# Return stage of a two-layer expert block: rows turned unscaled, the norm's scale applied in the add to x, and no meeting of engines ahead of the stage

### What is the reference?

```python
h = rmsnorm(x @ W_in.T, in_norm_w)
logits = h @ Wr.T
_, idx = jax.lax.top_k(logits + expert_bias, 2)
g_topk = jax.nn.softmax(jnp.take_along_axis(logits, idx, axis=-1), axis=-1)
gates = jnp.zeros_like(logits).at[jnp.arange(N)[:, None], idx].set(g_topk)
for e in range(8):                      # 8 experts, hidden width 512
    oe = rmsnorm(silu(h @ Wg[e].T) * (h @ Wu[e].T) @ Wd[e].T, enorm_w[e])
    out = out + gates[:, e:e + 1] * oe
s_hat = rmsnorm(out, out_norm_w) @ W_out.T
# outside: x = x + 0.5 * s_hat
```

### Which lines change?

The rows are turned on TensorE as `mix` leaves them; `scale_mix` is gone. The norm's scale, a value per token, is applied in `add_x`, which becomes four instructions of 128 columns with a scale per row; the factor 0.5 goes into the root (`4.0 / P` and `eps_four`, which is four times the epsilon), and the norm's weight is multiplied into `w_out` once, in layer 0. The lags are shorter: 2, 3 and 4 in place of 4, 5, 6 and 7. The logits of each token's two pairs are picked out on VectorE at the first slot tile of the expert stage (`logits_of_pairs`), so that the softmax works on 128 columns (pairs) in place of 512 (experts). The meeting between the expert and the return stage is taken out; SyncE waits for the scatters itself before it loads. Not shown: the renumbered stages, a column of its own for each trial of a table load, the declarations, and `eps_four`'s memset.

```diff
@@ -979,6 +981,7 @@
                 if layer == 0:
+                    dve.tensor_scalar(w_out[:, :], w_out[:, :], out_norm[:, 0:1], None, ALU.mult)
                     split_bias()
@@ -294,7 +295,8 @@
                 end_stage(sp, stage + 1)
-                end_stage(sp, stage + 2)
+                for u in range(4):
+                    sp.wait_ge(scattered[u], 4 * (layer + 1) * SLOT_TILES)
@@ -310,12 +312,12 @@
                 else:
-                    staggered(sp, GROUPS, BACK, [(0, load_back), (10, store_x)])
-                end_stage(sp, stage + 3)
+                    staggered(sp, GROUPS, BACK, [(0, load_back), (6, store_x)])
+                end_stage(sp, stage + 2)
             ffn(0, 2)
-            end_stage(sp, 6)
-            ffn(1, 7)
+            end_stage(sp, 5)
+            ffn(1, 6)
             sp.wait_ge(x_stored, 16 * GROUPS)
@@ -419,14 +421,13 @@
                 staggered(pe, SLOT_TILES, 4, [(0, turn_slots), (1, gate_and_up), (2, down)], before=read_experts)
-                end_stage(pe, stage + 2)
...
                 def turn_mix(i, u):
-                    pe.wait_ge(mix_scaled, off + i + 1)
+                    pe.wait_ge(mixed, off + i + 1)
                     wait(pe, mix_t_ready, off + i - 1)
                     for k in range(QUAD):
-                        last = pe.transpose(psum[:, u, k * P:(k + 1) * P], h[:, u, k, :], ident[:, :])
+                        last = pe.transpose(psum[:, u, k * P:(k + 1) * P], ln[:, u, k, :], ident[:, :])
                     last.then_inc(mix_turned, 1)
@@ -437,8 +438,8 @@
-                staggered(pe, GROUPS, 2, [(5, turn_mix), (6, product_out)])
-                end_stage(pe, stage + 3)
+                staggered(pe, GROUPS, 2, [(2, turn_mix), (3, product_out)])
+                end_stage(pe, stage + 2)
@@ -608,8 +613,7 @@
                 act_e.wait_ge(route_exp, 2 * layer + 1)
-                act_e.activation(gates[:, :, :], scratch[:, :, :], ACT.Exp).then_inc(route_exp, 1)
-                end_stage(act_e, stage + 2)
+                act_e.activation(pair_gate[:, :, :], sel[:, :, :], ACT.Exp).then_inc(route_exp, 1)
@@ -626,16 +630,16 @@
                     act_e.wait_ge(mix_sumsq, off + i + 1)
-                    act_e.activation(rms[:, u % 2, :], sumsq[:, u % 2, :], ACT.Sqrt, scale=1.0 / P, bias=eps_rms[:, 0:1]).then_inc(mix_rms_ready, 1)
+                    act_e.activation(rms[:, u % 2, :], sumsq[:, u % 2, :], ACT.Sqrt, scale=4.0 / P, bias=eps_four[:, 0:1]).then_inc(mix_rms_ready, 1)
...
                     wait(act_e, y_done, off + i - 1)
-                    act_e.activation(h_t[:, u % 2, :], psum[:, u % 2, :], ACT.Copy, scale=out_norm[:, 0:1]).then_inc(mix_t_ready, 1)
+                    act_e.activation(h_t[:, u % 2, :], psum[:, u % 2, :], ACT.Copy).then_inc(mix_t_ready, 1)
                 load_table(ACT.Sqrt)
-                staggered(act_e, GROUPS, BACK, [(5, keep_mix_t), (3, square_mix), (0, root_back)])
-                end_stage(act_e, stage + 3)
+                staggered(act_e, GROUPS, BACK, [(3, keep_mix_t), (2, square_mix), (0, root_back)])
+                end_stage(act_e, stage + 2)
@@ -740,9 +744,6 @@
                 staggered(pool, SLOT_TILES, 8, [(1, gather), (0, next_gathers), (SCATTER_LAG - 1, next_scatters), (SCATTER_LAG, scatter)])
-                for u in range(4):
-                    pool.wait_ge(scattered[u], 4 * (n0 + SLOT_TILES))
-                end_stage(pool, stage + 2)
@@ -752,7 +753,7 @@
                 staggered(pool, GROUPS, BACK, [(1, scale_first)])
-                end_stage(pool, stage + 3)
+                end_stage(pool, stage + 2)
@@ -998,7 +1001,21 @@
+                def logits_of_pairs():
+
+                    then(dve.tensor_tensor(scratch[:, :, :], slot_of[:, :, :], over_experts(pair_slot[:, 1, :]), ALU.is_equal))
+                    then(dve.tensor_tensor(picked[:, :, :], picked[:, :, :], scratch[:, :, :], ALU.subtract))
+                    dve.tensor_tensor(scratch[:, :, :], scratch[:, :, :], logits[:, :, :], ALU.mult)
+                    then(dve.tensor_tensor(picked[:, :, :], picked[:, :, :], logits[:, :, :], ALU.mult))
+                    dve.tensor_reduce(sel[:, 1, :], scratch[:, :, :], AX.X, ALU.add)
+                    then(dve.tensor_reduce(sel[:, 0, :], picked[:, :, :], AX.X, ALU.add))
+                    then(dve.tensor_tensor(per_token[:, 0, :], sel[:, 0, :], sel[:, 1, :], ALU.max))
+                    dve.tensor_tensor(sel[:, :, :], sel[:, :, :], per_token[:, 0:1, :].broadcast_to([P, TOP, TILES]),
+                                      ALU.subtract).then_inc(route_exp, 1)
+
                 def times_up(i, u):
+                    if isinstance(i, int) and i == 0:
+                        logits_of_pairs()
                     dve.wait_ge(silu_done, n0 + i + 1)
@@ -1011,24 +1028,10 @@
-                then(dve.tensor_scalar(scratch[:, :, :], picked[:, :, :], -1.0, 1e30, ALU.add, ALU.mult))
-                then(dve.tensor_tensor(scratch[:, :, :], scratch[:, :, :], logits[:, :, :], ALU.add))
-                then(dve.tensor_reduce(per_token[:, 0, :], scratch[:, :, :], AX.X, ALU.max))
-                dve.tensor_tensor(scratch[:, :, :], scratch[:, :, :], over_experts(per_token[:, 0, :]),
-                                  ALU.subtract).then_inc(route_exp, 1)
                 dve.wait_ge(route_exp, 2 * layer + 2)
-                then(dve.tensor_reduce(per_token[:, 0, :], gates[:, :, :], AX.X, ALU.add))
+                then(dve.tensor_tensor(per_token[:, 0, :], pair_gate[:, 0, :], pair_gate[:, 1, :], ALU.add))
                 then(dve.reciprocal(per_token[:, 1, :], per_token[:, 0, :]))
-                then(dve.tensor_tensor(gates[:, :, :], gates[:, :, :], over_experts(per_token[:, 1, :]), ALU.mult))
-                end_stage(dve, stage + 2)
-
...
-
-                then(dve.tensor_tensor(scratch[:, :, :], slot_of[:, :, :], over_experts(pair_slot[:, 1, :]), ALU.is_equal))
-                then(dve.tensor_tensor(scratch[:, :, :], scratch[:, :, :], gates[:, :, :], ALU.mult))
-                then(dve.tensor_reduce(pair_gate[:, 1, :], scratch[:, :, :], AX.X, ALU.add))
-                then(dve.tensor_tensor(scratch[:, :, :], gates[:, :, :], scratch[:, :, :], ALU.subtract))
-                then(dve.tensor_reduce(pair_gate[:, 0, :], scratch[:, :, :], AX.X, ALU.add))
+                then(dve.tensor_tensor(pair_gate[:, :, :], pair_gate[:, :, :], per_token[:, 1:2, :].broadcast_to([P, TOP, TILES]), ALU.mult))
@@ -1041,7 +1044,7 @@
                     dve.wait_ge(first_scaled, off + i + 1)
-                    wait(dve, mix_scaled, off + i - 1)
+                    wait(dve, mix_turned, off + i - 1)
                     wait(dve, mix_sumsq, off + i - 1)
@@ -1049,22 +1052,20 @@
-                def scale_mix(i, u):
+                def add_x(i, u):
+
...
                     dve.reciprocal(rrms[:, u % 2, :], rms[:, u % 2, :]).then_inc(mix_rrms, 1)
-                    wait(dve, mix_turned, off + i - 1)
                     dve.wait_ge(mix_rrms, off + i + 1)
-                    dve.tensor_tensor(h[:, u % 2, :, :], ln[:, u % 2, :, :],
-                                      rrms[:, u % 2, :].unsqueeze(2).broadcast_to([P, QUAD, P]), ALU.mult).then_inc(mix_scaled, 1)
-
-                def add_x(i, u):
                     dve.wait_ge(y_done, off + i + 1)
-                    xs = x[:, bass.ds(i * QUAD, QUAD), :].rearrange("p k m -> p (k m)")
-                    dve.scalar_tensor_tensor(out=xs, in0=psum[:, 2 + u % 2, :], scalar=0.5, in1=xs, op0=ALU.mult,
-                                             op1=ALU.add).then_inc(x_added, 1)
-
-                staggered(dve, GROUPS, BACK, [(4, scale_mix), (2, mix), (7, add_x), (1, scales)])
-                end_stage(dve, stage + 3)
+                    for k in range(QUAD):
+                        xs = x[:, bass.ds(i * QUAD + k, 1), :].rearrange("p a m -> p (a m)")
+                        last = dve.scalar_tensor_tensor(out=xs, in0=psum[:, 2 + u % 2, k * P:(k + 1) * P], scalar=rrms[:, u % 2, k:k + 1],
+                                                        in1=xs, op0=ALU.mult, op1=ALU.add)
+                    last.then_inc(x_added, 1)
+
+                staggered(dve, GROUPS, BACK, [(2, mix), (4, add_x), (1, scales)])
+                end_stage(dve, stage + 2)
```

More of the change, by code:

```diff
@@ L129, in build @@
         spare_row = sb("spare_row", [P, SLOT_TILES])
-        eps_ln, eps_rms, table_trial = sb("eps_ln", [P, 1]), sb("eps_rms", [P, 1]), sb("table_trial", [P, 1])
+        eps_ln, eps_rms, table_trial = sb("eps_ln", [P, 1]), sb("eps_rms", [P, 1]), sb("table_trial", [P, 16])
+        eps_four = sb("eps_four", [P, 1])
         logits = sb("logits", [P, TILES, EXPERTS])
-        gates = sb("gates", [P, TILES, EXPERTS])
+        sel = sb("sel", [P, TOP, TILES])
         picked = sb("picked", [P, TILES, EXPERTS])
@@ L496, in attention @@
                                                    (15, add_state), (18, read_state), (21, product_o)])
```

(22 more changed lines are left out.)

### Where does the old version spend its time?

The page is one execution under the profiler, slowest core; times in us unless marked ns, Lnnn a source line. Parts: engine busy times, 40 slices in busy tenths (PEclk is TensorE's granted clock), DMA queues, the critical chain, the costliest instruction groups (busy, mean ns, idle before and its releaser), DMA issues. The chain is left out here.

```text
span 1605.4 us, 35777 instructions
## 1 busy us (share of the span) xinstructions
PE 1293.8 (81%) x9368; PEld 1127.5 (70%) x9369; DVE 1028.7 (64%) x2892; ACT 866.9 (54%) x2779; POOL 935.7 (58%) x973
## 2 busy tenths in 40 slices
PE   5724999999999936888888766824999999999936
PEld 4712999999999825455555445812999999999925
DVE  4698444444444478699999997697444444444478
ACT  4645556555565555544444324745555555555555
POOL 4301677677767521798888655401677767767521
PEclk8855999999999957899999997955999999999967
DMA  7510111111111162000000000300111111111165
GB/s 179 179 51 10 44 45 45 45 45 46 44 42 48 37 164 55 1 2 0 0 0 0 1 1 20 86 1 9 43 47 45 45 45 45 46 42 48 37 161 164
DMA packets 83287, 78.88 MB, mean 49 GB/s; under 512 B 11425, under 2 KB 72481, under 8 KB 82849
## 3 DMA queue, kind: packets, MB, share of 16 engines
q1 hardware_dynamic: 65824, 42.04, 9.3%
q0 software_dynamic: 17408, 36.24, 7.8%
HBM read 47.28 MB, written 30.97 MB: 49 GB/s over the span
## 5 line engine op out<-in xcount | busy, mean ns | idle before, releaser
L1004 DVE TENSOR_TENSOR act_t<-silu,psum 128x512 f32<-128x512 f32 x272 | 187.0, 688 | 298.5 <-ACT silu L596 297.7
L738 POOL DMA_INDIRECT out_dram<-slot_out,scatter_now x272 | 270.0, 993 | 163.9 <-DVE slot_out L1009 77.7
L731 POOL DMA_INDIRECT slot_h<-h_dram,gather_now x272 | 271.5, 998 | 87.4 <-issue 70.2
L406 PE MATMUL psum<-slot_ht,ln 128*128 128x128 f32 x2176 | 300.1, 281 | 10.0 <-DVE ln L999 3.6
L409 PE MATMUL psum<-slot_ht,ln_t 128*128 128x128 f32 x2176 | 289.2, 276 | 0.0
L417 PE MATMUL psum<-w_down,act_t 128*128 x2176 | 287.6, 275 | 1.2 <-DVE act_t L1004 1.2
L406 PEld LDWEIGHTS psum<-slot_ht,ln 128*128 128x128 f32 x2176 | 266.6, 193 | 26.2 <-DVE ln L999 26.0
L409 PEld LDWEIGHTS psum<-slot_ht,ln_t 128*128 128x128 f32 x2176 | 266.7, 193 | 0.0
L417 PEld LDWEIGHTS psum<-w_down,act_t 128*128 128x128 f32 x2176 | 264.8, 192 | 1.6 <-issue 1.6
L596 ACT ACTIVATE silu<-psum 128x512 f32<-128x512 f32 x272 | 161.8, 595 | 171.7 <-PE psum L409 171.7
L999 DVE COPY ln<-w_gate 128x512 f32 x272 | 115.4, 425 | 129.4 <-PE psum L409 125.5
(11 more groups left out here) (182 smaller groups left out, 2178.2 us busy)
## 6 DMA issues: line engine op xcount, KB each, us to landing
wide<-out_dram SPq DMA_DIRECT2D x64, 264.0 KB, 3.2
h_dram<-h SPq DMA_DIRECT2D x32, 256.0 KB, 2.3
slot_h<-h_dram,gather_now POOLq DMA_INDIRECT x272, 2.5
out_dram<-slot_out,scatter_now POOLq DMA_INDIRECT x272, 2.3
out_x<-x SPq DMA_DIRECT2D x16, 256.0 KB, 3.0
w_gate<-in_wg SPq DMA_DIRECT2D x1, 2048.0 KB, 7.8
w_up<-in_wu SPq DMA_DIRECT2D x1, 2048.0 KB, 12.3
w_down<-in_wd SPq DMA_DIRECT2D x1, 2048.0 KB, 16.7
```

The costliest lines, as they stand in the source:

```text
L406: pe.matmul(psum[:, 1 + u % 2, c * P:(c + 1) * P], gate_now[:, u % 2, c * P:(c + 1) * P], slot_ht[:, u % 2, :], start=True, stop=True)
L731: pool.indirect_dma_start(out=slot_h[:, u % 4, :], out_offset=None, in_=h_dram[:, :], in_offset=bass.IndirectOffsetOnAxis(ap=gather_now[:, ...
L738: pool.indirect_dma_start(out=out_dram[:, :], out_offset=bass.IndirectOffsetOnAxis(ap=scatter_now[:, u:u + 1], axis=0), in_=slot_out[:, u ...
L1004: dve.tensor_tensor(act_t[:, u % 2, :], silu[:, u % 2, :], psum[:, 3 + u % 2, :], ALU.mult).then_inc(act_done, 1)
```

### How fast was the old version?

| | before |
|---|---|
| median of 3 runs | 1607.11 us (1606.3 to 1613.33) |
| profiled execution, its time | 1607.2 us |
| profiled execution, its span | 1605.4 us |
| TensorE matmul busy | 1293.8 us (81%) |
| TensorE weight load busy | 1127.5 us (70%) |
| VectorE busy | 1028.7 us (64%) |
| ScalarE busy | 866.9 us (54%) |
| GpSimd busy | 935.7 us (58%) |
| granted TensorE clock, mean | 0.893 |

### What did the forecast say?

VectorE was taken to set the return stage's pace. Per layer, 4.97 us won at the meeting less 1.1 us lost in the return stage, over two layers, made -7.7 us: 1599.4 us, range 1591 to 1606.

### What happened to the run time?

New time over old: 0.9943, so faster.

The changed kernel takes 1604.77 us (median of 20 runs, 1583.92 to 1609.12) against 1609.91 us for the kernel before (20 runs, 1603.89 to 1614.61). The ratio of the two is 0.9943, 95% interval 0.9917 to 0.997. The profiled execution took 1602.89 us, its span is 1601.0 us. Four of the 20 executions took 1584 to 1589 us and the other sixteen 1602 to 1609, and the ratio, which is taken over fast executions alone and leaves out the five slowest (1608 to 1609), gives 9 us where the medians differ by 5.

What follows compares the result with a forecast made beforehand.

Steps and rivals of the forecast that it cites:

- the meeting: Between last scatter and loads back: no more waiting for GpSimd's drain, 4.97 us won per layer.
- Taking the scaling off VectorE would win nothing: Return stage: the mix waits bare behind GpSimd's scaling, so a pass takes about 4.0 us against 3.81.
- The prediction's rival: Return stage: VectorE also waits for TensorE's product, 4.8 us per pass, 1620 us in all; chance of slower 0.07.
- The loss by longer passes: Return stage: 13 full passes of about 4.0 us in place of 3.81 lose 2.5 us per layer.
- The gain in the tail: End of the return stage: the shorter lag, 4 turns not 7, gives back about 1.4 us, by estimate.
- The early logits: Start of the expert stage: picking out logits fits into VectorE's wait for the first expert tile; no cost set.

### Why was the prediction right, and where its terms were off?

The prediction of 1599.4 us (1591 to 1606) held the time, 1604.77 us, and its direction. It gave 0.48 to a gain of over 0.5% and 0.45 to less; the ratio, 0.9943, lies on that border. The forecast gain was 7.7 us; the medians give 5.1 us and the two spans 4.4. That they lie so close is in part luck: the meeting brought slightly more than was set, two errors in the return stage nearly cancelled, and a loss of 6.0 us that the sum did not hold fell inside the range.

- **The meeting was worth 5 us per layer: right.** The prediction took GpSimd's drain of 4.97 us, part of the meeting of engines between the expert and the return stage, out of the way between the last scatter's landing and the loads back. The stretch from the last scatter's issue to the first mix fell from 13.30 and 13.36 us to 8.00 and 8.18 us. With the meeting alone put back it was 13.87 and 13.05 us again, and the kernel took 1615.53 us where the kernel before took 1606.05 us. This is the main cause of the gain; the rest of the change, without it, costs 0.6%, most of it by the moved loop of the last point. The long drain itself now runs at the end of the return stage, 6.07 and 6.05 us in place of 1.15, where the last adds cover it by 0.9 us.
- **Taking the scaling off VectorE would win nothing: right, and the larger finding.** The prediction saw that the scaling of the mixed rows hid GpSimd's work on the first rows, and that the mix would now stand bare behind that work. VectorE lost 42.7 us of scaling over both layers; its wait for GpSimd ahead of the mixes rose from 5.7 to 38.0 us and its adds by 14.1 us. With the add to x moved into that wait the pass fell from 4.1 to 2.9 us, the wait to 6.9 us, and the kernel took 1574.58 us. What the prediction did not see is that the hiding was not free: a scaling takes 0.69 us when GpSimd is idle, so 32 of them are 22 us of work, and some 20 of the 42.7 us were the scaling standing still while GpSimd worked. The prediction's rival, a pass of 4.8 us held up by TensorE's product (1620 us in all), had no row behind its 4.8; the product held the adds up for only 2.7 us in all.
- **The loss by longer passes was mis-sized: 2.5 us per layer predicted, 4.2 to 4.3 measured.** The prediction set 13 passes of 4.0 us against 13 of 3.81. But in the kernel before the add to x came in only at the seventh turn, and the four passes between the first one and its coming in took 3.2 to 3.3 us. And in the loop the new pass is 4.1, not 4.0: the first add and the second scales each start 0.13 us later than in the unrolled turns, behind an instruction that computes an address, which nothing hides any more.
- **The gain in the tail was mis-sized too: 1.4 us predicted, an estimate with no row behind it, 3.3 and 3.9 measured.** From the sixteenth mix to the last add it was 9.19 and 9.78 us and is 5.86 and 5.85. The two errors nearly cancel: the return stage from its first mix to its last add got 1.0 and 0.3 us longer, where 1.1 was predicted.
- **The early logits cost nothing: wrong, by a route that the sum did not hold.** The prediction said that picking out the logits early fits into VectorE's wait for the first expert tile. It does but for 0.3 and 0.6 us. But the ten instructions that the change puts ahead of VectorE's expert loop moved that loop in the code, and its turn of four slot tiles went from 11.81 to 12.01 us in the first layer: 6.0 us over the stage. Ten idle instructions put ahead of that loop in the kernel before, without any early logits, did the same (12.01 us, 403.65 us for the stage against 397.52); what in the loop's place does it stays open. This took back more than half of what the meeting gave: -10.5 (meeting) + 8.5 (passes) - 7.3 (tail) + 6.0 (loop's place), and about -1 elsewhere, make the -4.4 us of the two spans.

### What carries over to other kernels?

Before an operation is taken off the engine that sets the pace, look at what ran under it: work of another engine that it covered becomes a wait, and the gain comes only when another step is moved into the gap. A meeting of engines costs its slowest drain, here 4.97 us; one engine that waits for exactly the data it needs did the same here for 5 us less, and left the drain to a place where other work covered it. And when a stage that the change doesn't touch gets slower by a fixed step per loop turn, compare the waits at the loop's end and try the old kernel with idle instructions in front, before blaming the new work.

### What was not expected of the hardware?

**A loop's place in the code.** The first layer's expert loop of VectorE, unchanged but with 10 or 32 further instructions ahead of it, took 12.01 and 11.90 us per turn of four slot tiles in place of 11.81. The difference sits in two waits at the end of a turn, ahead of the last instruction and across the jump, some 0.1 us each. What sets it was not found.

**Of GpSimd and one kind of VectorE's instructions, the one that starts first holds the other up.** The kernel before, the scaling and GpSimd's work on the first rows, in both layers:

```profile
581.84 0.69 DVE L1057 TENSOR_TENSOR h<-ln,rrms 128x512 f32<-128x512 f32 x1
581.89 1.54 POOL L751 TENSOR_TENSOR scaled_first<-wide,back_scale 128x512 f32<-128x512 f32 x1 [2.27 <-DVE back_scale L1039]
...
1543.22 1.04 POOL L751 TENSOR_TENSOR scaled_first<-wide,back_scale 128x512 f32<-128x512 f32 x1 [1.56 <-DVE back_scale L1039]
...
1543.73 1.07 DVE L1057 TENSOR_TENSOR h<-ln,rrms 128x512 f32<-128x512 f32 x1
...
1568.25 1.04 POOL L751 TENSOR_TENSOR scaled_first<-wide,back_scale 128x512 f32<-128x512 f32 x1 [2.77 <-DVE back_scale L1039]
...
1568.37 1.47 DVE L1057 TENSOR_TENSOR h<-ln,rrms 128x512 f32<-128x512 f32 x1
...
1594.79 0.69 DVE L1057 TENSOR_TENSOR h<-ln,rrms 128x512 f32<-128x512 f32 x1
```

The scaling takes 0.69 us alone (the last row; four of the 32 ran so), 1.07 with 0.53 us of GpSimd's work over it and 1.47 with 0.92. So half of the scaling's 1.47 us was GpSimd's doing. In 27 of the 28 that met GpSimd's work, the scaling began second and ended 0.55 us after GpSimd, whenever it had begun. In the 28th (the first two rows) it began 0.05 us ahead of GpSimd: it took its 0.69 us, and GpSimd took 1.54 us in place of 1.04.

The adds to x, with one input in PSUM, run at 344 ns whether GpSimd works over them (with the add moved ahead of the mix, 67 of 128 lie under it almost whole) or not (as changed), and GpSimd takes 1.04 us in both. The add is another operation than the scaling, but attention in the kernel before shows that this is not the reason: the add's operation with two SBUF inputs (`phi<-exps,relus`) took 0.43 us the one time it ran alone and 1.19 us on average with GpSimd's work over it, and the scaling's operation with one input in PSUM (`wide<-psum,phi`) 0.55 us on average either way. The Trainium skill, GPSIMD Engine Reference, section Specifications, says that GpSimd shares its SBUF interfaces with VectorE, with contention for instructions with two SBUF inputs; the trace agrees, with 0.69 against 1.47 us. That makes the add to x the better cover for GpSimd than the scaling was.
